# A recommendation network on one core: the first part's t1 layer done tile by tile, the next tiles' steps placed later

## The diff under test

In part 0 the layer t1 is done as eight strips of 128 samples for the first tile and eight for the second, in place of eight of 256. The first tile's strips stand in `first_part()` between the second tile's flips and pair bursts, the second tile's in `mixed()` where the eight wide ones stood. The later layers of part 0 read both halves. The steps of the next part's second tile stand about two strips later in every part (flips from 15 and 16 to 16 and 18), those of its first tile one.

```diff
+FIRST_TILES = [(0, P), (P, P)]
...
+def first_t1(tile):
+    return [("strip", FIRST_TILES[tile], "t1", m) for m in range(LAYERS["t1"][3])]
+
+def whole(part):
+    return PARTS[0] if part in FIRST_TILES else part
...
-    second = features(part, 1)
-    steps += features(part, 0) + piece("t3", 0, 1) + second[:1] + stacks(part, 0) + second[1:2]
-    steps += piece("t3", 2, 3) + second[2:] + stacks(part, 1)
+    second, alone = features(part, 1), first_t1(0)
+    steps += features(part, 0) + piece("t3", 0, 1) + second[:1] + stacks(part, 0) + alone[:3] + second[1:2] + alone[3:4]
+    steps += second[2:3] + piece("t3", 2) + alone[4:5] + second[3:5] + piece("t3", 3) + alone[5:6] + second[5:]
+    steps += alone[6:] + stacks(part, 1)
...
-NEXT_AT = [(8, 9, 10, 11, 12, 13, 15, 15, 16, 17, 18, 18, 19, 21) for _ in PARTS]
-NEXT_AT[0] = (9, 10, 12, 13, 14, 15, 17, 16, 17, 18, 18, 19, 19, 22)
+NEXT_AT = [(9, 10, 11, 12, 13, 14, 16, 16, 18, 19, 19, 20, 20, 22) for _ in PARTS]
+NEXT_AT[0] = (10, 11, 12, 13, 14, 15, 17, 17, 20, 21, 21, 22, 22, 22)
...
-    strips = strips_of(part, "t1", "t2", "t3", "t4")
+    strips = (strips_of(part, "t1") if part != PARTS[0] else first_t1(1)) + strips_of(part, "t2", "t3", "t4")
...
-        if s[1] != part:
+        if whole(s[1]) != whole(part):
...
-            made = ("x", k if s[2] == 1 else None)
+            made = ("x", k if s[2] == int(part != FIRST_TILES[0]) else None)
...
-            return regions[region]
+            start = step[1][0] % CHUNK
+            return regions[region][:, :, :, start:start + step[1][1]]
```

## The program it belongs to

```python
# B = 2048 samples, 26 tables, E = 128, all float32
fm = emb_table[jnp.arange(N_CAT)[None, :], cat_idx]          # 2048 x 26 x 128
h = jax.nn.relu(dense_x @ Wd1 + bd1)                         # 13 -> 512
h = jax.nn.relu(h @ Wd2 + bd2)                               # 512 -> 256
dense = jax.nn.relu(h @ Wdf + bdf)                           # 256 -> 128
Z = jnp.concatenate([fm, dense[:, None, :]], axis=1)         # 27 vectors a sample
S = jnp.einsum('bie,bje->bij', Z, Z)
interactions = S[:, iu, ju]                                  # 351 pairs
x = jnp.concatenate([interactions, dense], axis=-1)          # 479
x = jax.nn.relu(x @ Wt1 + bt1)                               # -> 1024
x = jax.nn.relu(x @ Wt2 + bt2)                               # -> 1024
x = jax.nn.relu(x @ Wt3 + bt3)                               # -> 512
x = jax.nn.relu(x @ Wt4 + bt4)                               # -> 256
return jax.nn.sigmoid(x @ Wo + bo)
```

## Where the time went without the edit

| | |
|---|---|
| median of 3 runs | 612.45 us (604.71 to 613.99) |
| the profiled execution | 605.56 us, span 603.7 us |
| TensorE matmul busy | 552.1 us (91%) |
| TensorE weight load busy | 526.6 us (87%) |
| GpSimd busy | 397.4 us (66%), its last gather starts at 526.72 us |
| VectorE, ScalarE busy | 242.8 us (40%), 217.3 us (36%) |
| chain that ended last | GpSimd 65%, issue 21%, TensorE 10% |

### Profiler output for the unedited kernel

The page is one execution under the profiler, slowest core; times in us unless marked ns, Lnnn a source line. Parts: engine busy times, 40 slices in busy tenths (PEclk is TensorE's granted clock), DMA queues, the critical chain, the costliest instruction groups (busy, mean ns, idle before and its releaser), DMA issues.

```text
span 603.7 us, 17900 instructions
## 1 busy us (share of the span) xinstructions
PE 552.1 (91%) x7993; PEld 526.6 (87%) x7993; DVE 242.8 (40%) x613; ACT 217.3 (36%) x419; POOL 397.4 (66%) x421
## 2 busy tenths in 40 slices
PE   0997449999999999999999999999999999999997
PEld 0685449988899999999999899999999999999997
DVE  6764644653442433252334244334325333524111
ACT  1776213634241423242343324242424233332222
POOL 5777777777777777777777777777777777700000
PEclk9999658999999999999999999999999999999999
DMA  6646657897347343833364335634383437400500
GB/s 129 152 124 124 124 123 213 308 386 210 55 103 213 54 55 55 262 56 55 54 207 113 52 54 121 198 55 56 51 264 55 54 54 221 96 8 1 195 16 1
DMA packets 34738, 71.33 MB, mean 118 GB/s; under 512 B 8044, under 2 KB 23932, under 8 KB 30644
## 3 DMA queue, kind: packets, MB, share of 16 engines
q0 software_dynamic: 13312, 27.29, 27.9%
q1 hardware_dynamic: 20632, 42.72, 20.5%
q10 hardware_dynamic: 720, 0.21, 0.2%
HBM read 61.78 MB, written 8.40 MB: 116 GB/s over the span
## 4 chain that ended last, share of the span: by engine, by line
POOL 65%; issue 21%; PE 10%; DVE 1%; DMA 1%; ACT 0%; POOLq 0%; DVEq 0%
POOL gathered L490 65%; PE acc L737 10%; DMA gathered<-table,row_of 1%; DVE rows L606 1%; PE unit L783 0%; DVE feats L498 0%; POOLq L268 0%; ACT h L649 0%; PE bank L750 0%; DVE h L547 0%; ACT acc L650 0%; DVE feats L497 0%; PE bank L765 0%; PE unit L790 0%; DVE gathered L505 0%
## 5 line engine op out<-in xcount | busy, mean ns | idle before, releaser
L490 POOL DMA_INDIRECT gathered<-table,row_of x416 | 396.7, 954 | 129.6 <-issue 126.5
L737 PE MATMUL acc<-h,wt 128*128 128x256 f32 (+1 forms) x2232 | 298.2, 290 | 6.1 <-DVE h L547 5.5
L737 PEld LDWEIGHTS acc<-h,wt 128*128 128x128 f32 x2232 | 277.9, 191 | 13.5 <-DVE h L547 6.9
L649 ACT ACTIVATE h<-acc,bias 128x256 fp32r<-128x256 f32 (+1 forms) x104 | 51.1, 491 | 242.9 <-PE acc L737 242.9
L547 DVE TENSOR_TENSOR h<-acc,h 128x256 fp32r<-128x256 f32 (+1 forms) x104 | 45.8, 441 | 229.3 <-ACT acc L650 219.2
L737 PE MATMUL acc<-x,wt 128*128 128x256 f32 (+2 forms) x768 | 99.0, 290 | 1.8 <-DVE x L533 1.4
L737 PEld LDWEIGHTS acc<-x,wt 128*128 128x128 f32 (+2 forms) x768 | 96.2, 197 | 2.5 <-DVE x L533 1.9
L783 PE MATMUL unit<-feats 128*27 128x26 f32 x4096 | 54.5, 194 | 10.2 <-issue 7.2
L783 PEld LDWEIGHTS unit<-feats 128*27 128x27 f32 x4096 | 45.9, 107 | 20.6 <-issue 9.6
L677 ACT ACTIVATE feats<-bank 128x512 f32<-128x512 f32 (+1 forms) x56 | 56.9, 1095 | 16.1 <-PE bank L765 15.6
L765 PE MATMUL bank<-eye,gathered 128*128 128x128 f32 x416 | 54.5, 281 | 8.5 <-DMA gathered<-table,row_of 8.4
(11 more groups left out here) (49 smaller groups left out, 159.7 us busy)
## 6 DMA issues: line engine op xcount, KB each, us to landing
wt<-split_t SPq DMA_DIRECT2D x21, 1024.0 KB
raw<-w_t SPq DMA_DIRECT2D x17, 512.0 KB, 4.9
split_t<-wt SPq DMA_DIRECT2D x8, 1024.0 KB, 9.3
gathered<-table,row_of POOLq DMA_INDIRECT x416, 3.5
wt_fourth<-split_t SPq DMA_DIRECT2D x1, 1024.0 KB, 5.4
wt_fifth<-split_t SPq DMA_DIRECT2D x1, 1024.0 KB
raw<-w_d SPq DMA_DIRECT2D x1, 512.0 KB
feats<-xT SPq DMA_DIRECT2D x4, 104.0 KB
```

The costliest lines, as they stand in the source:

```text
L490: nc.gpsimd.indirect_dma_start(gathered[:, t % SLOTS, c, :], None, table, bass.IndirectOffsetOnAxis(row_of[:, t, c:c + 1], 0)).then_inc(ga ...
L649: nc.scalar.activation(parts[0], source, ACT.Relu, bias=b)
L737: mm = nc.tensor.matmul(result, strip[0:height, a, k, :], given[0:height, b, k, :], start=(n == 0 and (a, b) == (0, 0)), stop=(n == len(bl ...
```

## A guess before measuring

The end was taken to follow when TensorE gets ahead of the old schedule, down to a floor set by GpSimd's gathers. 6 us gained less some 2 left about 4; with a fuller start possibly helping, 612.45 became 606 us, range 597 to 623.

## Measured

The edit cost 4.3% of the run time.

| | before | after |
|---|---|---|
| median of 4 runs | 611.11 us | 635.06 us |
| lowest, highest | 604.71, 613.99 us | 629.04, 639.64 us |
| profiled execution, span | 605.56, 603.7 us | 629.04, 627.2 us |
| mean granted TensorE clock | 0.975 | 0.958 |

The change made the kernel slower: ratio 1.0428, 95% interval 1.0371 to 1.0484.

A forecast was written before the change was run, and what follows sets the result against it.

The forecast's parts named there:

- The price of a narrow matmul: First part's t1: 128 columns cost 70 to 130 ns, taken as 100; second tile's 96 take 9.6 us, 6 us gained.
- The clock: TensorE's granted clock, 0.50 from 75 to 90 us, then 0.82 for 15; a better one might make the lead 6 us.
- The idle stretch: TensorE busy 6.97 of 15 us before 90; 96 matmuls moved in, strips delaying the second tile's stack some 2 us.
- Two strips later: Flips moved behind two strips of 3.12 us, so the floor set by GpSimd's gathers falls by 6 us.
- The strongest way to slower: Narrow matmul at plain f32 pace, about 230 ns: TensorE some 17 us late, about 629 us; slower by over 2%: 0.21.
- The wide t1's 16 us: Second tile's t1 in the first part before the change: about 16 us, up to 104 us.
- the disappearance of the gather waits: Last gather lands at 530.13 us, where TensorE waited 0.68 us; later flips lower that floor by 6 us.

## Review

### Why the prediction was wrong

The forecast was 606 us with a range to 623; the kernel took 635.06 against 611.11 us. Of the direction it had one chance in five for what happened.

**The main cause.** Two costs of about equal size make up the 24 us, and each was run alone. The first part's t1 in narrow strips doubles its matmuls, and a matmul of 128 columns is hardly cheaper than one of 256. The later places put the second tile's stack right ahead of the next t1, where TensorE waits for it. Keeping only the narrow t1 strips gives 616.34 against 605.3 us (ratio 1.016). Keeping only the later places gives 618.62 us (1.024). The sum is 4.0% of the 4.3%.

**The price of a narrow matmul (the step that failed first).** I took 100 ns for 128 columns, by going down from 253 ns for 512 and 130 for 256, and counted 6 us gained on the second tile's t1. It is 121 ns at the full granted clock (24 in 2.90 us) and 212 ns at half of it (93 in 19.76 us), against 130 and 211 ns for 256 columns. Halving the columns saved 9 ns of 130 at the full clock and nothing at the lower, and there were 192 matmuls instead of 96. The Trainium skill, "TensorE: Matmul & The Clock Gate", section "LDWEIGHTS (loading the stationary operand)", says that loading weights takes a time set by their columns and gives columns/1.2 in ns, an estimate of 107 ns for the 128 of each matmul here. The trace does not bear the figure out: one such load lasts 192 ns at the full clock (median of 24) and 334 ns at the lower (median of 91), with the next matmul's load overlapping it. The loads are busy for 18.91 of 19 us behind the stack, as the matmuls are, but no run varied the weights, so what sets the 121 ns is not shown. The sustained 81 ns for 128 columns that the Trainium skill has in "TensorE: Matmul & The Clock Gate" under "Back-to-back issue gap" is not what these fp32r matmuls show: 121 ns.

**The clock (missing from the sum).** I counted on a clock at least as good as before. After the stack, TensorE was busy 18.91 of 19 us and stayed at 0.51 granted, almost all of it at 1.2 GHz; the clock was back only between 120 and 121 us, when the wide t2 had run for 5 us. The kernel before was back at 2.4 GHz by 96 us. The width decided it: with the second tile's strips twice as wide, and the same number of matmuls, the clock was back by 102 us and t1 ended 15.0 us after the stack instead of 21.3. All three traces with narrow strips there stay low until 120 us, and all five with wide ones are back within 9 us of the stack. The Trainium skill, "TensorE: Matmul & The Clock Gate", section "HAM oscillation — how this bites in real kernels", has the array fall to its lower clock over waits for data. The clock did fall behind two waits here, of 1.01 and 0.89 us around the stack, though they are shorter than the waits of its example, and what kept it down was no gap.

**The idle stretch (mis-sized).** I let the strips moved between the flips (transposes of the gathered rows) and the bursts (pair products) delay the second tile's stack by 2 us; it was 7.1 (87.32 to 94.38). Three of them stand ahead of the last flips and took 7.92 us at granted 0.50; the flips then ended at 82.6 us instead of 76.1, and the bursts began at 84.00 instead of 76.88. The stretch was idle only because the flips and bursts waited in it, and they were the path. With 4.7 us more from the stack to t2 (21.3 against 16.6) this makes the 11.8 us by which t2 of the first part starts late.

**Two strips later (only half read).** I read the later places as a lower floor under the gathers. That floor was worth little: moving the flips by one strip with the stack in place ended the waits for gathers, 2.6 us in all, and gave a ratio of 0.998. What I left out is the other end of the schedule, a cost that I put at nothing. The stack needs 3.4 us of VectorE transposes after the last burst, and then a split of x before t1. Before, two or three strips stood between the last burst and the stack at all seven ends (one for each part with a following one), and at six of them a strip of 1.5 us behind the stack; after, the stack stands right ahead of t1, with 3 us of strips between it and the last burst, or none in the first part. TensorE waits 9.9 us for rows and 5.4 for x over seven ends, against none and 0.9 before. Moving the bursts and the stack alone brought these waits (8.8 and 5.4 us) and a ratio of 1.035.

**The strongest way to slower** that I named, plain f32 pace at 230 ns and 629 us, came near the time by a wrong mechanism. The narrow matmul did run at 212 ns in one stretch, but at the lower clock, where 256 columns take as long (211 ns); at the full clock it takes 121 ns and is no slower than the wide one. And the t1 strips bring half of the loss only.

**What held.** The wide t1's 16 us between the stack and t2 of the kernel before, and the disappearance of the gather waits; neither was worth anything without the rest.

**What stays open.** Why a wait of 1 to 2 us lowers the clock at some ends and not at others. How far the cost of the later places goes: 1.024 with all steps late, 1.035 with only bursts and stack late. Of the 8.7 us between these two profiles 5.1 are stops of TensorE in which it waits for nothing that the profile shows, and what makes those is not known. Whether the first tile's strips would pay behind the last flips and bursts was not tried.

### What to carry to other kernels

Before splitting a matmul by its moving columns, find what one costs at either width: where 256 columns cost 130 ns and 128 cost 121, halves nearly double the time, and a run of them was seen to stay at the lower clock on top. An idle stretch on the path is a place for other work only behind the steps that wait in it, not ahead of them. When steps move later in an interleaved schedule, check the consumer end too: six ends with 4.5 us of strips ahead of the stack and one behind it had no wait for rows or x here, and with 3 us ahead and none behind each waited 1.6 to 1.9 us.

### What the runs showed of the hardware

TensorE can be busy 18.91 of 19 us and stay at the lower granted clock (0.51) when its fp32r matmuls have 128 columns; with 256 columns it was back within 5 to 6 us of the stack (96.33 to between 101 and 102 us). At the lower clock both widths take the same: 93 narrow ones in 19.76 us, 14 wide ones in 2.95 us. And four bursts of 64 short matmuls back to back stop TensorE for up to 2.5 us with no wait in the profile: nine stops and 12.6 us behind 125 us, all but one of them (0.5 us) in such groups, against three stops and 2.9 us in the kernel before. Behind three of the seven groups the next wide matmuls ran slower as well (33 in 5.70 us against 4.21, in one case at a granted clock of 0.57).
